# A k-NN threshold moves from GpSimd to VectorE, its check mark from GpSimd to ScalarE, and the TensorE flag behind the gather

### Which function is being tuned?

```python
x = x + _L0_conv_ref(_gn(x), ...)          # group norm of 32 groups, then:
# x_flat: 4 images, N = 1024 points, C = 128 channels; emb: 32 wide
emb = jnp.einsum('bnc,ec->bne', x_flat, dist_w)
sq = jnp.sum(emb * emb, axis=-1)
d2 = sq[:, :, None] + sq[:, None, :] - 2.0 * jnp.einsum('bne,bme->bnm', emb, emb)
dist = jnp.sqrt(jnp.clip(d2, 0.0))
_, idx = jax.lax.top_k(-dist, K)           # K = 24 nearest of every point
knn_mask = jnp.zeros((B, N, N), bool).at[bi, ni, idx].set(True)
adj = (knn_mask & (dist <= 10.0)) | jnp.eye(N, dtype=bool)[None]
X_lin = x_flat @ fc_w.T + fc_b
S = (adj_f / De[:, None, :]) @ adj_f.transpose(0, 2, 1) / Dv[:, :, None]   # De, Dv: column and row sums
out_flat = S @ X_lin + x_flat
# batch norm with gamma and beta over all images, then o * sigmoid(o)
```

### Which lines change?

The bound is now computed by VectorE, right behind the third MAX8 and two of the next tile's chunks. Its wait for the buffer (`signed`) is on VectorE, and the semaphore `ranked` is gone. The marks are computed by ScalarE as a second steep sigmoid over the row sums, behind the drain of a later key tile. On TensorE `flag(k - 1)` comes behind `gather` of its step instead of ahead of it (the last three steps aside). GpSimd keeps its other work, in the same order, and gets one more memset at the start.

```diff
@@ -511,12 +512,12 @@
                         norms(EMB_STEPS[k - 1])
                     for bb, h in X_STEPS.get(k, []):
                         fill_x(bb, h)
-                    if k > 0 and not early:
-                        flag(k - 1)
                     if k == 1:
                         group_variances(2, 2, B)
                     if (b, t) in GATHER:
                         gather(*GATHER[b, t])
+                    if k > 0 and not early:
+                        flag(k - 1)
                     if k < 4:
                         keep_busy(3)
             scatter(ALL - 3)
@@ -608,6 +609,17 @@
                     act.wait_ge(ht_in[k % HS], 16 * (k // HS))
                 act.activation(H[:, k % HS, :], key[:, k % KEYS, :], ACT.Sigmoid, scale=KEY_SCALE,
                                bias=bound[:, k % THRS:k % THRS + 1], accum_out=cs[:, b, t:t + 1]).then_inc(s["signed"], 1)
+
+            def mark(k):
+
+                b, t = divmod(k, TILES)
+                act.wait_ge(s["signed"], k + 1)
+                if k == 0:
+                    act.wait_ge(s["setup"], 5)
+                if k >= THRS:
+                    act.wait_ge(s["flagged"], k - THRS + 1)
+                act.activation(marks[:, k % THRS:k % THRS + 1], cs[:, b, t:t + 1], ACT.Sigmoid, scale=-STEEP,
+                               bias=most[:, :]).then_inc(s["marked"], 1)
 
             def t_high(b):
                 if b > 0:
@@ -649,6 +661,8 @@
                         t_high(b - 1)
                     if k + AHEAD < ALL:
                         drain_key((k + AHEAD) // TILES, (k + AHEAD) % TILES)
+                    if k > 0:
+                        mark(k - 1)
                     if k in EMB_STEPS:
                         squares(EMB_STEPS[k])
                     if k - 1 in EMB_STEPS:
@@ -656,6 +670,7 @@
                     for bb, h in X_STEPS.get(k, []):
                         drain_x(bb, h)
             adjacency(ALL - 1)
+            mark(ALL - 1)
             t_high(B - 1)
             widen_last()
             spread_copy(B - 1)
@@ -672,6 +687,7 @@
             pool.memset(minus_half[:, :], -0.5).then_inc(s["setup"], 1)
             pool.memset(one_b[:, :], 1.0).then_inc(s["setup"], 1)
             pool.memset(cwork[:, 1, CHUNKS * 8:CHUNKS * 8 + 8], LAST_IN).then_inc(s["setup"], 1)
+            pool.memset(most[:, :], (NEAREST + 0.5) * STEEP).then_inc(s["setup"], 1)
 
             def normalise(b):
                 pool.tensor_scalar(xn[:, b, :], x_sb[:, b, :], gn_nm[:, b:b + 1], gn_rs[:, b:b + 1],
@@ -719,24 +735,6 @@
                 pool.wait_ge(s["o_used"], 2 * b + h + 1)
                 pool.tensor_tensor(y[:, b, h * HALF:(h + 1) * HALF], prod[:, h, :], xn[:, b, h * HALF:(h + 1) * HALF],
                                    ALU.add).then_inc(s["y_ready"], 1)
-
-            def limit(k):
-
-                b, t = divmod(k, TILES)
-                pool.wait_ge(s["ranked"], k + 1)
-                if k >= THRS:
-                    pool.wait_ge(s["signed"], k - THRS + 1)
-                pool.tensor_scalar(bound[:, k % THRS:k % THRS + 1], top[:, k % THRS, 2, 7:8], noise[:, b, t:t + 1], -STEEP,
-                                   ALU.min, ALU.mult).then_inc(s["limited"], 1)
-
-            def mark(k):
-
-                b, t = divmod(k, TILES)
-                pool.wait_ge(s["signed"], k + 1)
-                if k >= THRS:
-                    pool.wait_ge(s["flagged"], k - THRS + 1)
-                pool.tensor_scalar(marks[:, k % THRS:k % THRS + 1], cs[:, b, t:t + 1], float(NEAREST), None, ALU.is_le)\
-                    .then_inc(s["marked"], 1)
 
             def group_inverse():
                 pool.wait_ge(s["gvar_in"], 1)
@@ -766,8 +764,6 @@
             for b in range(B):
                 for t in range(TILES):
                     k = b * TILES + t
-                    if k > 0:
-                        mark(k - 1)
                     if k in X_MIDDLE:
                         x_middle(*X_MIDDLE[k])
                     if k in X_LOW:
@@ -787,8 +783,6 @@
                         widen(kk)
                     if b > 1 and t in (5, 6):
                         residual(b - 2, t - 5)
-                    limit(k)
-            mark(ALL - 1)
             widen(ALL - 2)
             for h in range(2):
                 residual(B - 2, h)
@@ -851,8 +845,6 @@
                         candidates(k + 1, range(first, end))
 
                 src = cand[:, k % 2, :, :].rearrange("p c e -> p (c e)")
-                if k >= THRS:
-                    dve.wait_ge(s["limited"], k - THRS + 1)
                 if k == 0:
                     dve.wait_ge(s["setup"], 4)
                 dve.wait_ge(s["step"], chain[0])
@@ -864,11 +856,22 @@
                     ahead(4 * r + 2, 4 * r + 4)
                     dve.wait_ge(s["step"], replaced)
                     src = cwork[:, r, 0:CHUNKS * 8]
-                dve.max(top[:, k % THRS, 2, :], cwork[:, 1, :]).then_inc(s["ranked"], 1)
+                found = signal(dve.max(top[:, k % THRS, 2, :], cwork[:, 1, :]))
                 ahead(8, 10)
+                dve.wait_ge(s["step"], found)
+                limit(k)
                 for g in RELEASE[k]:
                     read_flag(g)
                 ahead(10, CHUNKS)
+
+            def limit(k):
+                b, t = divmod(k, TILES)
+                if t == 0:
+                    dve.wait_ge(s["noise_made"], 3 * (b + 1))
+                if k >= THRS:
+                    dve.wait_ge(s["signed"], k - THRS + 1)
+                dve.tensor_scalar(bound[:, k % THRS:k % THRS + 1], top[:, k % THRS, 2, 7:8], noise[:, b, t:t + 1], -STEEP,
+                                  ALU.min, ALU.mult).then_inc(s["limited"], 1)
 
             def read_flag(g):
                 i = LEAD[g[0]]
```

More of the change, by code:

```diff
@@ L147, in build @@
         one_b = sb("one_b", [P, 1], BF16)
+        most = sb("most", [P, 1])
         least = sb("least", [P, 1])
@@ L172, in build @@
                  "x_hi x_res x_mid "
-                 "x_lo ranked limited signed marked flagged flag_read noise_made key_used h_ready h_used t_scaled t_hi "
+                 "x_lo limited signed marked flagged flag_read noise_made key_used h_ready h_used t_scaled t_hi "
                  "t_lo widened widened_last gvar_in bn_var rdv_ready rdv_out dvb_in spread dvb_made o_ready o_used y_ready step slow_step stats_done bn_sd "
```

### Where does the old version spend its time?

One profiled execution on the slowest core, in us unless ns is written; L12 is line 12 of the kernel. 1 busy time (PEld: TensorE's weight loads), 2 busy tenths in 40 slices (PEclk: granted clock), 3 DMA queues, 4 the chain that ended last, 5 costly groups with the idle time before them and its releaser, 6 DMA issues.

```text
span 200.0 us, 4146 instructions
## 1 busy us (share of the span) xinstructions
PE 165.8 (83%) x1262; PEld 106.5 (53%) x1264; DVE 145.4 (73%) x859; ACT 107.7 (54%) x185; POOL 95.2 (48%) x159
## 2 busy tenths in 40 slices
PE   7889998899849996999999799779867996499400
PEld 2323632465427834566668386546546875488300
DVE  1657699879494939977599999392999880269963
ACT  2045877985757969555494824444865320225081
POOL 1003154666676166767521396677446476460000
PEclk9996699999999999699999669999999999889955
DMA  5801000528060906653150877050512895020038
GB/s 171 308 7 1 2 3 1 65 44 108 2 108 13 97 0 93 153 74 76 34 104 1 54 150 119 0 108 0 107 23 37 180 134 97 13 52 3 0 124 297
DMA packets 44410, 14.83 MB, mean 74 GB/s; under 512 B 41816, under 2 KB 42456, under 8 KB 44384
## 3 DMA queue, kind: packets, MB, share of 16 engines
q1 hardware_dynamic: 43520, 14.14, 37.9%
q10 hardware_dynamic: 864, 0.40, 0.8%
HBM read 4.02 MB, written 2.13 MB: 31 GB/s over the span
## 4 chain that ended last, share of the span: by engine, by line
PE 33%; issue 23%; POOL 21%; ACT 11%; DVE 8%; DVEq 1%; ACTq 1%; POOLq 0%
PE pg L402 9%; PE pt L428 8%; PE po L453 7%; POOL wide L711 6%; ACT H L609 5%; PE pt L474 3%; POOL xn L720 3%; POOL xr L689 3%; DVE cand L843 2%; POOL bound L729 2%; PE po L365 2%; ACT key L600 2%; DVE xn L1035 2%; PE po L389 2%; POOL marks L738 1%
## 5 line engine op out<-in xcount | busy, mean ns | idle before, releaser
L843 DVE MAX8 cand<-key 128x8 f32<-128x64 f32 x512 | 79.6, 210 | 0.4
L609 ACT ACTIVATE H<-key,bound 128x1024 bf16<-128x1024 f32 x32 | 36.7, 1147 | 44.8 <-POOL bound L729 44.2
L428 PEld LDWEIGHTS pt<-xp,H 128*128 128x128 bf16 x768 | 47.2, 101 | 20.4 <-issue 16.5
L428 PE MATMUL pt<-xp,H 128*128 128x128 bf16 (+1 forms) x768 | 51.8, 227 | 2.8 <-DVE t L928 2.8
L402 PE MATMUL pg<-right,left 64*128 64x512 f32 x128 | 45.8, 696 | 2.4 <-ACT key L600 1.5
L600 ACT ACTIVATE key<-pg 128x512 f32<-128x512 f32 x64 | 34.6, 588 | 13.1 <-PE pg L402 12.8
L711 POOL CAST wide<-HT 128x1024 fp32r<-128x1024 bf16 x31 | 31.6, 1040 | 4.9 <-DMA HT<-H 2.2
L738 POOL TENSOR_SCALAR marks<-cs 128x1 bf16<-128x1 f32 x32 | 7.2, 224 | 52.2 <-ACT H L609 50.9
L453 PE MATMUL po<-wide,tp 128*128 128x512 f32 x96 | 26.4, 420 | 1.0 <-ACT tp L617 1.0
L876 DVE COPY least<-misc 1x1 f32<-1x1 f32 x19 | 2.9, 153 | 28.4 <-PE misc L410 28.3
L402 PEld LDWEIGHTS pg<-right,left 64*128 64x128 f32 x128 | 14.0, 196 | 13.1 <-ACT key L600 5.7
(11 more groups left out here) (93 smaller groups left out, 190.4 us busy)
## 6 DMA issues: line engine op xcount, KB each, us to landing
out<-xn SPq DMA_DIRECT2D x7, 256.0 KB, 2.3
dvb<-inv_rows SPq DMA_DIRECT2D x3, 512.0 KB, 4.6
x_sb<-x SPq DMA_DIRECT2D x1, 1024.0 KB, 6.2
x_sb<-x SPq DMA_DIRECT2D x1, 512.0 KB, 3.4
HT<-H SPq DMA_TRANSPOSE x32, 3.3
x_sb<-x ACTq DMA_DIRECT2D x1, 256.0 KB, 3.1
x_sb<-x SPq DMA_DIRECT2D x1, 256.0 KB, 3.5
out<-xn SPq DMA_DIRECT2D x2, 128.0 KB, 2.4
```

What stands on the lines that cost most here:

```text
L428: mm = pe.matmul(pt[:, j // T_BLOCKS, at:at + wide], lhs, x_cols(b, t, q, wide), start=(t == 0 and j % T_BLOCKS == 0 and q == 0), stop=(t ...
L609: act.activation(H[:, k % HS, :], key[:, k % KEYS, :], ACT.Sigmoid, scale=KEY_SCALE, bias=bound[:, k % THRS:k % THRS + 1], accum_out=cs[:, ...
L843: ins = dve.max(cand[:, k % 2, c, :], key[:, k % KEYS, c * CHUNK:(c + 1) * CHUNK])
```

### How long did it take before?

| | |
|---|---|
| time, median of 3 runs | 204.16 us (202.46 to 204.79) |
| the profiled execution | 201.83 us, span 200.0 us |
| TensorE matmul busy | 165.8 us, 83% |
| VectorE busy | 145.4 us, 73% |
| ScalarE busy | 107.7 us, 54% |
| GpSimd busy | 95.2 us, 48% |
| chain that ended last | PE 33%, issue 23%, POOL 21%, ACT 11%, DVE 8% |

### What was expected?

The prediction took a ring across engines, not one full engine, to bound the steps, and the change to take GpSimd out of it. Terms: 204.2 - 5 - 1.5 - 4.5 = 193.2 us; predicted 193 us, range 186.5 to 199.5 us.

### What happened to the run time?

The edit saved 5.2% of the run time.

The changed kernel takes 193.12 us (190.72 to 195.35) against 202.37 us for the kernel before, timed beside it: ratio 0.9475, 95% interval 0.942 to 0.953. The profiled execution of it took 194.04 us, its span is 192.2 us, near the upper end of its own spread. Some executions of most kernels ran at a lower granted clock and took longer; the times given here take them in, and ratios with their intervals leave them out.

The account below looks back on a forecast made before the run.

Parts of the forecast that it names:

- the ring: Steps held by VectorE's key, GpSimd's bound and mark, ScalarE's H, TensorE's count; H waits 44.2 us in all for bounds.
- The sum: Forecast time added by stretches of the kernel: 204.2 - 5 - 1.5 - 4.5 = 193.2 us.
- 5 us off in the steps ahead of the gathers (35 to 79 us): VectorE works 32.9 of 44.0 us, TensorE is busy 39.1 us, partly on matmuls behind undrained banks; 5 us off.
- the marks on ScalarE fall into its idle time: The 32 small mark operations, estimated at 0.2 us, were to fit where ScalarE idles.
- Nothing in the first gather steps (79 to 106 us): TensorE works 26.2 of 27.0 us, so nothing to gain; the later flag was to cost nothing.
- 1.5 us in the steps of 106 to 134 us: VectorE works 23.5 and TensorE 25.0 of 28.0 us, so 1.5 us off.
- Nothing put down for the steps of 134 to 151 us: The stretches priced go from 106 to 134 us straight to 151 to 179 us; this one has no term.
- 4.5 us at the end: From 151 to 179 us, last bound starts 6.5 us after its MAX8; some returns as waits, so 4.5 us off.
- The stated way to a slower kernel: Marks behind key drains, flags behind gathers: late counts, TensorE stalls, VectorE waits as before; 208 us, slower by over 1% 0.05.
- 4.9 were put down for them: VectorE's added bounds, priced as the small copy of 153 ns: 32 of them are 4.9 us.

### Why was the prediction right, and where a step of it was not?

The main cause first. The kernel before lost its time to the order of GpSimd's program: its bulk work (splitting of x, widening, residuals) stood between the mark of one tile, which waits for that tile's H, and the bound of the next, for which the next H waits. With nothing moved between engines and only the bound put ahead of that work (in the last step the last mark too), the kernel took 190.5 us against 202.4 (ratio 0.932, interval 0.922 to 0.943), at least as good as the change's 193.1 us (ratio 0.9475, 0.942 to 0.953). With the bound alone moved to VectorE it took 192.5 us, the same as the whole change.

In what follows H k is the adjacency tile of step k (0 to 31), and "H 2 to H 11" is the time between the starts of these two on ScalarE, each read from one trace per kernel. Over the whole span the traces of before and after differ by 7.8 us. Of these 1.7 lie ahead of H 2, where the clock was lower in the trace of before, and are no gain of the change.

- **That GpSimd closes the ring and its removal frees it: right.** H waited 44.2 us for bounds before and 9.3 us after.
- **That 193 us would come of it: right, but how near it came is luck.** The sum took 11 us off 204.2. Timed beside each other the kernels took 202.4 and 193.1 us, 9.3 us apart, and the single terms missed in both directions, as follows.
- **5 us off in the steps ahead of the gathers (35 to 79 us): wrong.** From H 2 to H 11 the kernel took 40.0 us before and 41.7 us after. The step that failed is "the marks on ScalarE fall into its idle time". ScalarE was idle on average, but its program puts the mark behind a key drain and operand copies: one mark came 1.8 us after its row sums, TensorE stood 2.81 us at the flag and then ran at half of its clock for a while (filler matmuls 0.49 us each against 0.27; granted clock 0.66 from 35 to 40 us). With the marks put back on GpSimd the same steps took 36.7 us, as they did with the bound alone moved. So the bound's move does bring 3.4 us here and the mark's move costs 5.0. A row has the price of a mark on ScalarE as 296 ns, against the 0.2 us estimated; the Trainium skill (ScalarE: Activation LUTs, "Rules for kernel authors") gives about 0.3 us for an activation with a pointer bias, and the row agrees. The price cannot account for it, as nine marks at 0.1 us more are 0.9 us by estimate; the place can.
- **Nothing in the first gather steps (79 to 106 us): right for H 12 to 18** (27.0 and 27.2 us), where TensorE is full. The step just ahead, H 11 to 12, gave 2.0 us that the sum had not: there too the bound stood behind bulk work.
- **1.5 us in the steps of 106 to 134 us: right in direction, too small.** H 18 to 22 went from 22.7 to 15.5 us, 7.2 us. Measured on TensorE, from one of its count matmuls to another, the same four steps took 22.7 us before and 18.8 with the bound alone moved, 3.8 us; the rest is H running further ahead of TensorE. The mis-sized term took VectorE's and TensorE's busy shares of a 28 us window as the floor. Part of that window (106 to 113 us) was hardly held by the ring, while the three turns from 113 to 133 us took 7.4, 6.2 and 6.1 us where TensorE's own work takes 4.6. The loop should have been added up from its rows: 1.3 us for H, 0.2 mark, 4.2 bulk, 0.3 bound, and small gaps.
- **Nothing put down for the steps of 134 to 151 us: missed.** The sum leaves them out without a reason. H 22 to 28 took 21.2 us before and 24.8 after, so 3.6 us were given back, and both stretches together gained 3.6 us where the sum had 1.5. VectorE is busy 16.0 of 17 us from 134 to 151 us, the granted clock is 0.81 where it was 1.00, and in the kernels with a freed ring this part takes 24.5 to 25.3 us. The lead is spent on waiting for VectorE at one place, ahead of the first scatter of the last image: 2.84 us before, 3.56 us in the changed kernel, 5.02 with the bound alone moved. How much of the loss is VectorE and how much the clock behind that wait was not separated.
- **4.5 us at the end: right for the end by itself.** With GpSimd's order changed in the last step alone the kernel took 198.6 us against 203.2 (4.8 us by the ratio, 3.1 to 6.5). The whole change has only 2.2 us from H 28 on in its trace. TensorE had slightly more matmuls left there, 272 against 264 and 29.5 us of them against 28.3; the rest of the difference was not followed up.
- **The stated way to a slower kernel (late marks, late counts, TensorE stalled): it exists, and is smaller.** It cost 5.0 us from H 2 to 11, not the whole gain. The bounds took VectorE 196 ns each, 6.3 us in all, where 4.9 were put down for them. With the flag put back ahead of the gather it cost more: the kernel took 197.6 us, and TensorE idled 3.15 us ahead of the first gather. Moving the flag behind the gather is what kept that bill down. By itself it is worth nothing that was measured: with the bound on VectorE and the marks on GpSimd the kernel took 192.5 us with the flag ahead and 192.7 with it behind.

### What carries over to other kernels?

When an engine's small operation is awaited by the critical loop, look at what stands ahead of it in that engine's program and at what that work waits for in turn; add up the loop from rows (here 6.2 us a turn), rather than comparing busy shares. Try the order first: a small operation ahead of the bulk did on the same engine what moving it to another did, at no new cost. A small operation moved to a half-idle engine takes on the place in that engine's program, and a late signal can cost its wait and then slow matmuls besides.

### What did the runs show of the hardware that was not expected?

- A wait of 2.81 us on TensorE at 35 us was followed by matmuls at the lower of its two clocks (2.08 us for four key matmuls, 1.13 us otherwise), where a wait of 1.00 us at the same place, with the marks on GpSimd, was not (granted clock 1.00 from 30 to 37 us). The Trainium skill (TensorE: Matmul & The Clock Gate, "Part 1: The HAM clock gate") describes a clock that falls to 1.2 GHz when the engine idles; the rows agree in kind.
- The bound with its two pointer operands takes 196 ns on VectorE and 306 ns on GpSimd, the mark 296 ns on ScalarE and 213 to 224 ns on GpSimd: moving a 128x1 operation changed its busy time by about a tenth of a microsecond, in either direction.
